# First group's result sum, norm and transposes moved into the last tiles of the first expert stage

## The diff under test

Group 0's eight gathers are issued by POOL once 32 tiles are stored, in two lots, and read only the first 32 tiles of the list. DVE adds them behind tiles 42, 43, 50 and 51 of the first expert stage, takes the statistics behind tile 53 and writes the normed rows behind tile 57; PE transposes them behind tiles 61 and 63, and ACT copies them to xnt. The transposed hidden rows (ht_ps) have one PSUM bank in place of two, in both expert stages, which leaves bank 7 free for these transposes. The first chunk of value weights is loaded at tile 69 into spare room and split at the start of the attention; the other seven are loaded after the last down product, and each is split by ACT and DVE within the heads of group 0. The first projection waits for one half of xlo at a time.

```diff
--- before.py
+++ after.py
 TO_TILE = 1.5 * 2 ** 23 * P
+FIRST_ADDS = (42, 43, 50, 51)
 ADD_AT = 49
...
     return sum(list_steps(i // 2, i % 2) for i in range(2 * f + ph))
...
+ENOUGH_FIRST = FIRST + E
...
         got_tail = [[plain[s][:, tail_at + i * D:tail_at + (i + 1) * D] for i in range(8)] for s in range(2)]
+        first_at = [area[:, 2752 + i * D:2752 + (i + 1) * D] for i in range(4)]
+        raw_first = area[:, 2752:2752 + VO_CHUNK]
         q_sb, k_sb = area[:, 0:GT], area[:, GT:2 * GT]
...
         banks = [bank(f"bank{i}") for i in range(8)]
-        turn_ps, gu_ps, ht_ps, dn_ps = banks[0:2], banks[2:4], banks[4:6], banks[6:8]
+        turn_ps, gu_ps, ht_ps, dn_ps = banks[0:2], banks[2:4], banks[4], banks[5:7]
         q_ps, k_ps, v_ps, s_ps, pt_ps, z_ps, wo_ps = banks[0:7]
...
                         load_qk(i // 2 - 3)
+                    if f == 0 and i == MT - 3:
+                        sp.wait_ge(xnt_ps_done, la_pair(0) + 2)
+                        sp.dma_start(raw_first, vo_w[:, 0:VO_CHUNK]).then_inc(s_raw_vo[0], 16)
                     if f == 1 and i >= OUT_AT and (i - OUT_AT) % 5 == 0:
...
-            sp.wait_ge(y_done, MT)
-            for c in range(VO_CHUNKS):
+            sp.wait_ge(down_done, MT)
+            for c in range(1, VO_CHUNKS):
                 load_vo(c)
...
                 pe.wait_ge(h_done, n + 1)
-                if not early(n, 2):
-                    pe.wait_ge(hlo_done, n - 1)
+                if not early(n, 1):
+                    pe.wait_ge(hlo_done, n)
                 for c in range(2):
-                    last = nc.tensor.transpose(ht_ps[u % 2][0:HC, c * P:(c + 1) * P], hid[u][:, c * HC:(c + 1) * HC], ident[:])
+                    last = nc.tensor.transpose(ht_ps[0:HC, c * P:(c + 1) * P], hid[u][:, c * HC:(c + 1) * HC], ident[:])
                 last.then_inc(ht_done, 1)
...
                         down(f, i - 2, (u - 2) % UNROLL, at[i - 2])
+                    if f == 0 and i == 61:
+                        ln_transpose(la_pair(0), first_at[0:2], (logits_done, RB * RP))
+                    if f == 0 and i == 63:
+                        ln_transpose(la_pair(0) + 1, first_at[2:4])
                 turn_hidden(f, MT - 1, UNROLL - 1)
...
                 for k in range(KT):
+                    if H == 0:
+                        pe.wait_ge(xlo_done, k + 1)
                     last = three(ps[:], wqk[0][:, h, w, k, :], wqk[1][:, h, w, k, :], xhi[:, k, :], xlo[:, k, :], k == 0, k == KT - 1)
...
-            ln_transpose(la_pair(0), xn_at[0:2], (y_done, MT))
-            ln_transpose(la_pair(0) + 1, xn_at[2:4])
             pe.wait_ge(qk_lo, QK_CHUNKS)
-            pe.wait_ge(xlo_done, KT)
             head(0, 0, prev=False, prev2=False)
...
-            def split_vo():
-                for c in range(VO_CHUNKS):
-                    split_hi_of((s_raw_vo[c], 16), VO_AT, VO_CHUNK, c)
+            def split_vo(c):
+                split_hi_of((s_raw_vo[c], 16), VO_AT, VO_CHUNK, c)
...
+            def split_vo_first():
+                act.wait_ge(s_raw_vo[0], 16)
+                copy(wall[0][:, VO_AT:VO_AT + VO_CHUNK], raw_first).then_inc(split_hi, 1)
...
-            def x_split(m, used):
+            def x_split(m, *used):
                 act.wait_ge(xnt_done, la_pair(m) + 2)
-                act.wait_ge(*used)
                 for k in range(KT):
+                    if k < len(used):
+                        act.wait_ge(*used[k])
                     copy(xhi[:, k, :], xnt[:, k, :]).then_inc(xhi_done, 1)
...
                     act.wait_ge(down_done, n - 1)
-                copy(th[u % 2][0], ht_ps[u % 2][0:HC, 0:D]).then_inc(hhi_done, 1)
+                copy(th[u % 2][0], ht_ps[0:HC, 0:D]).then_inc(hhi_done, 1)
...
                         result(f, i - 2, (u - 2) % UNROLL)
+                    if f == 0 and i in (61, 63):
+                        xnt_copy(la_pair(0) + (i - 61) // 2, (i - 61) // 2, (logits_done, RB * RP))
                 hidden_hi(f, MT - 1, UNROLL - 1)
...
                     head(a * NH + h, h, nxt=a + 1 if sums and h == NH - 1 else None)
+                    if a == 0 and h % 2 == 0 and h // 2 + 1 < VO_CHUNKS:
+                        split_vo(h // 2 + 1)
                     if route:
...
-            split_vo()
-            for i in range(2):
-                xnt_copy(la_pair(0) + i, i, (logits_done, RB * RP))
-            x_split(0, (down_done, MT))
-            act.wait_ge(split_lo, E + VO_CHUNKS)
+            x_split(0, (gu_done, MT), (down_done, MT))
+            split_vo_first()
             head(0, 0, prev=False)
+            split_vo(1)
+            stored(act, 0, MT)
             head(1, 1)
...
                     v.tensor_tensor(wall[1][:, w], plain[1][:, w], f32(wall[0][:, w]), ALU.subtract).then_inc(split_lo, 1)
...
+            def split_first():
+                dve.wait_ge(split_hi, E + 1)
+                w = slice(VO_AT, VO_AT + VO_CHUNK)
+                v.tensor_tensor(wall[1][:, w], raw_first, f32(wall[0][:, w]), ALU.subtract).then_inc(split_lo, 1)
...
                 dve.wait_ge(hhi_done, f * MT + i + 1)
-                v.tensor_tensor(th[u % 2][1], ht_ps[u % 2][0:HC, 0:D], f32(th[u % 2][0]), ALU.subtract).then_inc(hlo_done, 1)
+                v.tensor_tensor(th[u % 2][1], ht_ps[0:HC, 0:D], f32(th[u % 2][0]), ALU.subtract).then_inc(hlo_done, 1)
...
                         result_rows(0, (i - 8) // 3)
+                    if f == 0 and i in FIRST_ADDS:
+                        add_tile(0, FIRST_ADDS.index(i), True)
+                    if f == 0 and i == 53:
+                        ln_stats(la_pair(0), TILES, 0, (add_step, 2 * TILES))
+                    if f == 0 and i == 57:
+                        ln_norm(la_pair(0), la_call(0), 2, 0, first_at)
                     if f == 1 and i < 4 * G and i % 4 == 3:
...
-            def add_tile(g, t):
...
-                if t == 0:
+            def add_tile(g, t, first=False):
...
+                if first:
+                    dve.wait_ge(s_got_first, 64 * (t // 2 + 1))
+                elif t == 0:
                     dve.wait_ge(s_got_tail[g % 2], 128 * (g // 2 + 1))
+                if first or t == 0:
                     passed()
-                at = 2 * TILES * (G + g) + 2 * t
+                at = 2 * t if first else 2 * TILES * (G + g) + 2 * t
                 for c in range(2):
-                    add_rows(g, t, c, got_tail[g % 2][2 * t + c])
+                    add_rows(g, t, c, first_at[2 * (t % 2) + c] if first else got_tail[g % 2][2 * t + c])
                     if c == 0:
...
-                add_results(4 * n, g, 2 * k, 2, got_at, (s_got, 64 if n == 0 else 64 * n))
+                add_results(4 * n, g, 2 * k, 2, got_at, (s_got, 64 * (n - 1)))
...
                     head(a * NH + h, a, nxt=a + 1 if sums and h == NH - 1 else None)
+                    if a == 0 and h % 2 == 0 and h // 2 + 1 < VO_CHUNKS:
+                        split(E, VO_AT, VO_CHUNK, (h // 2 + 1,))
                     if sums:
...
-            split(E, VO_AT, VO_CHUNK, range(2))
-            add_half(0, 0)
-            add_results(TILES, 0, 2, 2, xn_at, (s_got_first, 64))
-            split(E, VO_AT, VO_CHUNK, range(2, 4))
-            ln_stats(la_pair(0), TILES, 0, (add_step, 2 * TILES))
-            split(E, VO_AT, VO_CHUNK, range(4, 6))
-            ln_norm(la_pair(0), la_call(0), 2, 0, xn_at)
-            split(E, VO_AT, VO_CHUNK, range(6, VO_CHUNKS))
             x_split(0)
+            split_first()
             head(0, 0, prev=False, prev2=False)
+            split(E, VO_AT, VO_CHUNK, (1,))
             head(1, 0, prev2=False)
...
-            def gather(g, ts, got, signal):
+            def gather(g, ts, got, signal, tiles=MT):
...
                     for c in range(2):
-                        p.indirect_dma_start(got[2 * i + c], None, y_rows,
+                        p.indirect_dma_start(got[2 * i + c], None, y_rows[0:tiles * P, :],
                                              bass.IndirectOffsetOnAxis(ap=row_u[:, c, at:at + 1], axis=0)).then_inc(signal, 16)
             def gather_half(g, k):
-                if 2 * g + k > 0:
-                    pool.wait_ge(add_step, 4 * (2 * g + k))
+                pool.wait_ge(add_step, 4 * (2 * g + k))
                 pool.sem_inc(pool_passed, 1)
...
                 p.tensor_tensor(wall[1][:, cs], plain[1][:, cs], f32(wall[0][:, cs]), ALU.subtract).then_inc(qk_lo, 1)
+            pool.wait_ge(rows_step, 5)
+            stored(pool, 0, ENOUGH_FIRST)
+            for k in range(2):
+                if k:
+                    pool.wait_ge(add_step, 4)
+                gather(0, (2 * k, 2 * k + 1), first_at, s_got_first, ENOUGH_FIRST)
+            pool.wait_ge(rows_step, 5 * G)
+            ln_rstd(la_pair(0), la_call(0), TILES)
             stored(pool, 0, MT)
-            pool.wait_ge(rows_step, 5 * G)
-            gather_half(0, 0)
-            gather(0, (2, 3), xn_at, s_got_first)
```

(1 more changed line is left out.)

## The computation

```python
def _ffn(x, gate_up_proj, down_proj, router_w):      # 8 experts, top 2
    h = x.reshape(-1, D)
    ...
    def step(acc, per_expert):
        gup, dp, cw = per_expert
        gate, up = jnp.split(h @ gup.T, 2, axis=-1)
        y = jax.nn.silu(gate) * up @ dp.T
        return (acc + cw[:, None] * y, None)
...
x = L0_attn_x                                        # (16, 256, 256)
x = x + 0.5 * _ffn(_layernorm(x), gate_up_proj, down_proj, router_w)
x = x + _attn(_layernorm(x), W_K, W_Q, W_V, W_O)     # 16 heads of 128, causal
x = x + 0.5 * _ffn(_layernorm(x), gate_up_proj, down_proj, router_w)
```

## Where the time went without the edit

| what | us |
|---|---|
| time, median of 3 runs (1744.3 to 1745.38) | 1745.28 |
| the profiled execution's own time | 1745.1 |
| its span | 1743.3 |
| PE busy | 1556.7 (89%) |
| DVE busy | 1047.1 (60%) |
| ACT busy | 776.6 (45%) |
| POOL busy | 560.5 (32%) |
| PE busy in the stretch 250 to 260 us / 280 to 285 us / 305 to 310 us | 10.00 / 0.00 / 5.00 |
| four additions of gathered rows on DVE, 128x256 each | 1.91 |
| four norm writes on DVE, 128x256 each | 1.38 |

### Its profile

One profiled execution on the slowest core, in us unless ns is written; L12 is line 12 of the kernel. 1 busy time (PEld: TensorE's weight loads), 2 busy tenths in 40 slices (PEclk: granted clock), 3 DMA queues, 4 the chain that ended last, 5 costly groups with the idle time before them and its releaser, 6 DMA issues.

```text
span 1743.3 us, 32406 instructions
## 1 busy us (share of the span) xinstructions
PE 1556.7 (89%) x10304; PEld 1428.9 (82%) x10304; DVE 1047.1 (60%) x3520; ACT 776.6 (45%) x2213; POOL 560.5 (32%) x828
## 2 busy tenths in 40 slices
PE   5497992999999999999999999999999999559992
PEld 5487991889888888988888888898888999458992
DVE  6777664455556565565655555565565555577785
ACT  1343553444444444444444444444444444325551
POOL 2765002322232333333233333223323223210175
PEclk9998995999999999999999999999999999779996
DMA  6392433000000000000000000000000101133485
GB/s 237 108 302 78 127 110 133 13 13 2 1 25 1 25 13 14 19 13 20 7 19 14 13 19 19 13 7 19 16 10 26 30 30 42 41 112 110 135 250 170
DMA packets 71568, 102.65 MB, mean 59 GB/s; under 512 B 9328, under 2 KB 59120, under 8 KB 71408
## 3 DMA queue, kind: packets, MB, share of 16 engines
q1 hardware_dynamic: 39536, 48.14, 9.0%
q0 software_dynamic: 12288, 33.57, 6.1%
q10 hardware_dynamic: 19584, 18.88, 3.1%
HBM read 58.48 MB, written 42.07 MB: 58 GB/s over the span
## 4 chain that ended last, share of the span: by engine, by line
PE 72%; DVE 14%; POOL 6%; issue 5%; ACT 2%; DMA 1%; DVEq 0%; SPq 0%; POOLq 0%; ACTq 0%
PE bank L428 16%; PE bank L429 15%; PE bank L430 15%; PE bank L564 6%; PE bank L582 5%; PE bank L571 5%; PE bank L563 3%; POOL hi_plain L1328 3%; PE bank L583 3%; POOL area L1342 2%; PE bank L474 1%; PE bank L441 1%; PE bank L504 1%; DVE wall_lo L876 1%; PE bank L451 1%
## 5 line engine op out<-in xcount | busy, mean ns | idle before, releaser
L1342 POOL TENSOR_TENSOR area<-area,rsum 128x128 f32<-128x128 f32 (+1 forms) x512 | 248.4, 505 | 769.7 <-DVE rsum L1162 769.5
L691 ACT ACTIVATE area<-bank 128x512 f32<-128x512 f32 (+1 forms) x528 | 283.1, 538 | 440.6 <-PE bank L430 230.4
L428 PE MATMUL bank<-wall_hi,xhi 128*128 128x256 f32 (+2 forms) x1088 | 357.6, 329 | 20.4 <-DVE xlo L1074 20.0
L783 ACT ACTIVATE area<-area,nmax 128x128 f32<-128x128 f32 (+1 forms) x512 | 228.0, 447 | 257.4 <-DVE nmax L1156 257.4
L1168 DVE COPY area<-bank 128x384 f32<-128x384 f32 x256 | 142.6, 557 | 326.0 <-PE bank L571 325.1
L430 PE MATMUL bank<-wall_hi,xlo 128*128 128x256 f32 (+2 forms) x1088 | 322.4, 296 | 0.0
L429 PE MATMUL bank<-wall_lo,xhi 128*128 128x256 f32 (+2 forms) x1088 | 321.6, 296 | 0.0
L1156 DVE CUSTOM_DVE_ANT_0 area<-bank,causal 128x128 f32<-128x128 f32 (+1 forms) x512 | 162.6, 355 | 136.5 <-PE bank L564 134.5
L428 PEld LDWEIGHTS bank<-wall_hi,xhi 128*128 128x128 f32 (+1 forms) x1088 | 209.5, 193 | 29.1 <-issue 26.9
L428 PE MATMUL bank<-xhi,wall_hi 128*128 128x512 f32 x512 | 213.4, 417 | 8.1 <-DVE xlo L1139 5.3
L429 PEld LDWEIGHTS bank<-wall_lo,xhi 128*128 128x128 f32 (+1 forms) x1088 | 210.1, 193 | 0.1
(11 more groups left out here) (147 smaller groups left out, 2860.4 us busy)
## 6 DMA issues: line engine op xcount, KB each, us to landing
area<-x_slots SPq DMA_DIRECT2D x144, 128.0 KB
y_rows<-area ACTq DMA_DIRECT2D x72, 256.0 KB
lo_plain<-ffn_w_dram SPq DMA_DIRECT2D x16, 608.0 KB, 6.9
resid<-x_dram SPq DMA_DIRECT2D x8, 512.0 KB, 7.4
lo_plain<-qk_w_dram SPq DMA_DIRECT2D x8, 512.0 KB
lo_plain<-vo_w_dram SPq DMA_DIRECT2D x8, 512.0 KB, 7.3
out_dram<-resid SPq DMA_DIRECT2D x8, 512.0 KB, 3.3
x_slots<-causal SPq DMA_DIRECT2D x17, 128.0 KB
```

What stands on the lines that cost most here:

```text
L428: mm(out_, a_hi, b_hi, start=start, stop=False, **kw)
L691: copy = lambda o, i: nc.scalar.activation(o, i, ACT.Copy)
L783: nc.scalar.activation(prob[b][:, cs], prob[b][:, cs], ACT.Exp, bias=nmax[:, b, i:i + 1], scale=-1.0, accum_out=psum_e[:, b, i:i + 1]).the ...
L1342: p.tensor_tensor(prob[b][:, cs], prob[b][:, cs], rsum[:, b, i:i + 1].to_broadcast([P, w]), ALU.mult).then_inc(norm_done, 1)
```

## Forecast, written ahead of the run

Bound by PE nearly everywhere, but not where the change acts; 33.0 + 2.4 - 1.2 - 2 - 1.5 = 30.7 us saved, less about 1 us for unforeseen waits, gives 1715.5 us, 8 chances in 10 for 1711.5 to 1723.

## On the chip

The kernel now needs 1.6% less time.

The changed kernel takes 1717.03 us (median, 1715.66 to 1717.76) against 1745.33 us in the same comparison: 0.9839 of the time, 95% interval 0.9824 to 0.9854, 28.3 us less. The forecast was 1715.5 us, in the range 1711.5 to 1723. The profiled execution's span went from 1743.3 to 1716.0 us, 27.3 us less.

A forecast was written before the change was run, and what follows sets the result against it.

The forecast's parts named there:

- one chain: Between first expert stage and first projection: 34.9 us through store, weight loads, gathers, additions, statistics, norm, weight splits, split of x.
- The gap that stays: Between the stages: copy of last result, half the hi split, DVE's lo half, about 1.9 us; first projection 33.0 us sooner.
- The clock: At the first projection: with a gap of only 2 us PE runs at full speed, worth about 2.4 us more.
- Work moved into the tiles: First expert stage: eight transposes cost PE about 1.2 us, statistics and norm hold it up about 1 us each.
- 1 us in reserve: In the tiles: about 1 us taken off the saving for unforeseen waits.
- The single bank: Hidden rows in the expert tiles: costs nothing, as the lo part ends 0.5 us before the next transpose.
- The strongest way to slower: Single bank lengthens each of 144 tiles by 0.25 us, 36 us in all, about 1751 us; chance of slower 0.03.
- The splits within the heads: Heads of group 0, DVE and ACT half idle: seven weight splits cost 1.5 us in all.

## Looking back

### Why the prediction was right, and where its terms were off

**The main cause.** Before the change PE stood still for 34.9 us between the last product of the first expert stage and the first projection, but for eight transposes. Two chains ran there side by side and met on DVE: store, gathers, additions, statistics, norm and transposes, and the loads and splits of eight chunks of value weights. The first was the longer one, and each alone held the start for long. With only the gathers' chain moved into the tiles the first projection started 15.8 us sooner (283.02 us in place of 298.80) and the kernel took 1729.10 us against 1744.87; with only the weights moved it started 2.4 us sooner (296.39 us) and the time did not change measurably (1743.63 us). With both moved it started 30.07 us sooner, at 268.73 us, and the kernel took 28.3 us less. The two parts alone bring 18.2 us of start together; the other 11.9 us come only when both have left. The forecast told the gap as one chain, where there were two side by side; but since it let everything but the last split of x leave it, it came out near the truth. The chains also slowed each other. With only the weights moved, the second additions and the statistics were no longer parted by a pair of splits (2.06 us), and POOL's two steps for the norm took 1.28 us in place of 2.84 us, since no split ran on DVE beside them, as far as these two traces tell; the last store landed later, which took back 1.20 us.

**The gap that stays, forecast 1.9 us, measured 2.5 us.** The steps were the right ones (copy of the last result, hi half, lo half). What the forecast left out is 0.55 us on ACT between the copy of the result and the first hi split, in which ACT issues the store of the last rows (0.42 us). So the gap gave 32.4 us, forecast 33.0 us.

**The clock, forecast 2.4 us, measured 0.65 us.** This is the step that failed. The forecast took it that after a gap of only two microseconds PE would go on at full speed. In the changed kernel the granted clock was 0.87 of full speed from 265 to 270 us and 0.79 from 270 to 275 us; the products of the first projection began 0.43 us apart until 271.9 us and 0.23 us apart from 272.2 us, where before the change the wide spacing lasted 4.8 us. These are the levels 1.2 and 2.4 GHz, and what the engine did before the fall was to stand idle for 2.47 us. With the gap filled by 20 transposes that nobody needs the granted clock was 1.00 in both stretches, and the way from the first projection to the first row maximum fell from 6.87 to 5.29 us; it had been 7.52 us before the change. The 2.2 us between 7.52 and 5.29 are what was forecast for a clock that never falls; the change itself collected 0.65 of them. Even these need not come from the shorter gap: with the weights put back, after 16.61 us of idle time, the same way took 6.85 us. The Trainium skill ("TensorE: Matmul & The Clock Gate", "What's actually happening") says that the gate knows half and full speed only, and that the number of slow products at a kernel's start differs between runs of one kernel. The traces agree with the two levels: behind the first product there are spacings near 0.43 and 0.23 us and one in between where the level changes. The wide spacings number ten in the trace before, six in the one after, and six with the weights put back, so here too their number does not follow the length of the idle time.

**Work moved into the tiles, forecast 3.2 us and 1 us in reserve, measured 2.6 us.** From tile 42 to tile 71 the changed kernel fell back by 2.2 us: 0.47 us over the additions, 0.70 us over the statistics, 0.2 us over the norm, 0.9 us over the two groups of four transposes; 0.4 us came at the end of the stage. Since it had begun the stretch 0.28 us ahead, it left it 2.35 us behind. The forecast had 1 us each for statistics and norm, 1.2 us for the transposes and nothing for the additions. Before the change DVE stood idle 0.24 and 0.42 us at two places of each tile, and that took up part of each. The timeline of the changed kernel shows it at the additions of tile 43:

```profile
202.63 1.10 DVE L1140 SCALAR_TENSOR_TENSOR resid<-area,weight,resid 128x256 f32<-128x256 f32 x2
203.66 0.42 DVE L1098 TENSOR_TENSOR xlo<-bank,xhi 128x256 fp32r<-128x256 f32 x1
203.99 0.33 DVE L1104 SCALAR_TENSOR_TENSOR area<-area,bank 128x176 f32<-128x176 f32 x1
204.35 0.34 DVE L1106 TENSOR_TENSOR area<-area,bank 128x176 f32<-128x176 f32 x1
```

Behind the additions, 1.10 us long, there is no idle time until DVE has caught up; two tiles took 2.33 and 2.30 us in place of 2.11 us, and the next one 1.83 us.

**The single bank, forecast no cost.** Right. Put alone into the kernel before, it changed nothing measurable (1743.17 us against 1744.87, ratio 0.9985 to 1.0004), and 29 tiles took 61.11 us with one bank and with two. The strongest way to slower, 0.25 us on each of 144 tiles, did not come about: the lo part that frees the bank ends half a microsecond before the next transpose. Only the stage's last transpose, which has no products of a next tile in front of it, waits 0.64 us, and the stage ends 0.4 us later for it.

**The splits within the heads, forecast 1.5 us, measured 2.0 us.** They cost next to nothing at most of the seven places and about 0.8 and 1.2 us at two. The split of the second of the eight chunks (1.44 us on DVE) stands in front of a row maximum that before the change came 2.0 us after the first, and now came 3.7 us after it. And in head 10 a split meets the statistics of group 1, which were there already; the changed kernel's timeline:

```profile
367.91 1.23 DVE L895 TENSOR_TENSOR wall_lo<-lo_plain,wall_hi 128x1024 fp32r<-128x1024 f32 x1 [0.25 <-ACT wall_hi L703]
...
369.05 1.40 DVE L912 BATCH_NORM_STATS2 bnst<-resid 128x6 f32<-128x256 f32 x4
...
370.60 0.38 DVE L916 BATCH_NORM_AGGREGATE mv<-bnst 128x2 f32<-128x6 f32 x4
...
370.89 0.29 DVE L1189 CUSTOM_DVE_ANT_0 area<-bank,causal 128x128 f32<-128x128 f32 x1
```

The row maximum comes behind 3 us of other work and 1.5 us later than its neighbours. With the weights put back ahead of the first head the lead was 16.45 us at the group's first row maximum and 16.46 us in its last head, and with only the weights moved it fell from 2.82 to 0.87 us over the same way: it is the splits that give back.

**The sum.** 32.4 us of gap, less 2.35 us for the tiles (the 0.28 us of lead counted in), plus 0.65 of clock, less 2.0 in the heads, is 28.7 us at the end of group 0, where the trace has 28.7. The forecast had 33.0, less 4.2, plus 2.4, less 1.5: 29.7 us. The clock was 1.75 us too high and the tiles 1.85 us too dear, so the total was nearer than its terms; that they nearly cancel is luck. From group 0's end to the end of the kernel another 1.2 us went, and the forecast had nothing there: 0.3 us in the later groups, 0.9 us at the end of the attention, where the clock fell (see below).

### What to carry to other kernels

When an engine waits at the border of two stages, follow each chain that ends there on its own and ask what the start would be with one of them gone: here one half of the change alone was worth 16 us and the other nothing, and together they were worth 28. Work put into a tile loop costs little where it comes in short pieces: where DVE had 0.66 us of idle time in a tile, an addition of about 1 us or a norm of 1.4 us cost 0.1 to 0.2 us here, the statistics, 1.8 us in one piece, 0.7 us. It costs most where it meets other added work; look for what else already stands in the same step. And a gap shortened to a few microseconds need not give the clock back: count on it only where traces show gaps of that length without a fall.

### What the runs showed of the hardware that was not expected

- Behind a gap of 2.47 us the first projection ran at half clock, for 3.5 us, in the one trace of the changed kernel.
- The same code, with the same waits of 0.78 and 0.92 us before it, ran at full clock at the end of the attention before the change (granted 1.00 from 1494 to 1498 us) and at half after it (0.60 from 1466 to 1470 us). That is 0.9 us of the span, between the last row maximum (28.45 us ahead) and the second expert stage (27.52 us ahead), and no part of the diff stands there. The traces of the four other kernels all have a granted clock of 1.00 in the stretch that answers to it. So what the engine waited does not settle alone whether the clock falls, and a single trace with a fall or without one is weak evidence for its cause. The windows of this stretch, first the kernel before, then the changed one:

```profile
1494.00:1498.00 4.00, 2.76 (x17) 2.19 (x16) 2.04 (x5) 0.02 (x1) 1.93 (x4) 1.00 0.20 70
...
1462.00:1466.00 4.00, 2.93 (x20) 2.23 (x18) 3.06 (x12) 2.46 (x9) 2.12 (x4) 1.00 0.23 97
1466.00:1470.00 4.00, 3.37 (x14) 3.17 (x15) 1.21 (x4) 0.00 (x0) 1.79 (x3) 0.60 0.20 70
```

- The last store of the stage was slow to land beside the weight loads. Issued at 264.37 us before the change, it released the first gather at 269.84 us, 5.5 us later; with the loads issued 0.4 us ahead of it, as in the kernel with only the weights moved, it took 7.7 us (264.68 to 272.39 us). The Trainium skill ("Trainium Kernel Development and Optimization", "Key Constraints") says that transfers issued from SP, ACT and POOL run on the same 16 DMA engines and interleave; the trace fits, with a DMA share of 0.96 from 265 to 270 us and 1.03 from 270 to 275 us in that kernel. Whether it was the order of issue that made the difference no run tests. It cost the changed kernel nothing, since its gathers had left the gap.
- POOL's two small steps for the norm took 0.98 and 1.86 us in the gap before the change, with two splits running on DVE; over the 20 times that each runs in that trace the medians are 0.23 and 1.04 us, and with the splits moved away they took 0.24 and 1.04 us in the gap as well.
